# Four heads' maxima transposed together, and second scores three pairs behind the first

**Profile.** The page is one execution under the profiler, slowest core; times in us unless marked ns, Lnnn a source line. Parts: engine busy times, 40 slices in busy tenths (PEclk is TensorE's granted clock), DMA queues, the critical chain, the costliest instruction groups (busy, mean ns, idle before and its releaser), DMA issues. The chain is left out here.

```text
span 3426.6 us, 71326 instructions
## 1 busy us (share of the span) xinstructions
PE 2921.7 (85%) x25734; PEld 2184.7 (64%) x25734; DVE 2334.6 (68%) x8754; ACT 1799.3 (53%) x3579; POOL 872.0 (25%) x878
## 2 busy tenths in 40 slices
PE   2776688888877999999999999999999766899975
PEld 2665456666644666666766666766666554799953
DVE  2555554444575677788777778777778456899998
ACT  0000334444422456665666665666665446788876
POOL 0000430000161122222122222122222128433367
PEclk8667699999977999999999999999999866999987
DMA  7000124443310000000000000000000001466621
GB/s 168 6 9 19 37 86 120 118 117 118 93 45 26 6 11 11 11 11 11 2 11 11 11 11 11 2 11 11 11 11 11 6 5 36 159 198 199 197 61 47
DMA packets 108203, 175.18 MB, mean 51 GB/s; under 512 B 17216, under 2 KB 78176, under 8 KB 107744
## 3 DMA queue, kind: packets, MB, share of 16 engines
q1 hardware_dynamic: 99680, 153.98, 15.5%
q0 software_dynamic: 8192, 16.79, 1.7%
HBM read 131.00 MB, written 26.74 MB: 46 GB/s over the span
## 5 line engine op out<-in xcount | busy, mean ns | idle before, releaser
L268 DVE CUSTOM_DVE_ANT_0 bank<-bank,masks 128x256 f32<-128x256 f32 (+1 forms) x1536 | 504.0, 389 | 142.3 <-PE bank L247 138.7
L247 PE MATMUL bank<-l_kT,l_qT 32*128 32x128 f32 (+1 forms) x3072 | 400.7, 355 | 7.0 <-DVE l_tops L268 2.9
L1975 ACT ACTIVATE l_probsT<-bank 128x768 f32<-128x768 f32 x256 | 207.5, 811 | 373.3 <-PE bank L247 372.3
L1948 POOL TENSOR_TENSOR l_rinv<-l_ssm,w_neg_half 128x8 f32<-128x8 f32 x128 | 209.8, 1639 | 679.3 <-DVE l_ssm L2216 679.2
L247 PE MATMUL bank<-l_qm,l_kT 32*128 32x128 f32 (+1 forms) x3072 | 374.9, 338 | 0.8 <-DVE l_qm L1309 0.7
L147 POOL TENSOR_TENSOR l_rstd<-l_var,w_neg_half 128x2 f32<-128x2 f32 (+1 forms) x58 | 43.2, 746 | 977.7 <-DVE l_var L142 977.7
L247 PEld LDWEIGHTS bank<-l_kT,l_qT 32*128 32x128 f32 x3072 | 224.5, 189 | 92.0 <-issue 49.8
L2587 DVE RECIPROCAL l_rden<-l_den 128x256 f32<-128x256 f32 x128 | 224.0, 1750 | 54.9 <-ACT l_den L2514 54.5
L247 PEld LDWEIGHTS bank<-l_qm,l_kT 32*128 32x128 f32 x3072 | 242.3, 189 | 19.5 <-issue 6.5
L828 POOL DMA_INDIRECT l_back<-sorted_y,l_pos x128 | 124.3, 971 | 496.9 <-DMA sorted_y<-l_y_tile 457.8
L268 DVE DVE_READ_ACCUMULATOR2_ANT l_tops<- 128x1 f32 x1536 | 216.9, 141 | 0.6
(11 more groups left out here) (340 smaller groups left out, 7709.9 us busy)
## 6 DMA issues: line engine op xcount, KB each, us to landing
l_expert<-in_experts SPq DMA_DIRECT2D x72, 768.0 KB, 4.1
l_expert<-in_experts SPq DMA_DIRECT2D x72, 578.0 KB, 3.5
l_x_tile<-sorted_x SPq DMA_DIRECT2D x144, 64.0 KB, 4.1
sorted_y<-l_y_tile SPq DMA_DIRECT2D x144, 64.0 KB, 3.7
l_v_half<-l_v SPq DMA_DIRECT2D x32, 264.0 KB, 3.1
sorted_x<-x_all SPq DMA_DIRECT2D x18, 256.0 KB, 4.2
l_v_half<-l_v SPq DMA_DIRECT2D x32, 132.0 KB, 3.1
x_all<-in_x SPq DMA_DIRECT2D x16, 128.0 KB
```

The costliest lines, as they stand in the source:

```text
L247: lasts.append(pe.matmul(bank[:, at:at + n * P], lhs[:, c * P:(c + 1) * P], rhs[:, x0 * P:(x0 + n) * P], start=not masked, stop=(i == 1 or ...
L268: last = dve.tensor_tensor_reduce(out=two[:, i, keys], in0=two[:, i, keys], in1=mask[:, keys], scale=1.0, scalar=NEG, op0=ALU.add, op1=ALU ...
L1948: pool.tensor_tensor(rinv[:, i, :], ssm[:, i, :], g.neg_half[:, 0:LH], ALU.pow).then_inc(rinv_ready[l], 1)
L1975: Bt.took(act.activation(probsT[:, (j // 2) % 2, 2 * (j % 2):2 * (j % 2) + 2, :], two[:, :, 0:AW], ACT.Exp), rd, use)
```

**Timings so far.**

| what | value |
|---|---|
| time, median of 3 runs | 3440.62 us (3439.36 to 3457.44) |
| the profiled execution: its time, its span | 3428.46 us, 3426.6 us |
| PE busy over the span | 2921.7 us, 85% |
| DVE busy | 2334.6 us, 68% |
| ACT busy | 1799.3 us, 53% |
| POOL busy | 872.0 us, 25% |
| layer 1, expert tiles, 700 to 800 us | PE 82.59, DVE 47.24, ACT 45.07 us busy |
| layer 2, 1300 to 1400 us | PE 98.06, DVE 75.37, ACT 61.81 us busy |

**Reference program.**

```python
# layer 1: causal attention with a linear bias; its experts' part is left out here
scores = jnp.einsum('bhqd,bhkd->bhqk', q, k) / math.sqrt(dh) + alibi   # -inf above the diagonal
attn = jax.nn.softmax(scores, axis=-1)
out = jnp.einsum('bhqk,bhkd->bhqd', attn, v)
# layer 2: the same with a cumulated gate, once as it stands and once flipped in time
scores = q @ k * scale + gc[:, :, :, None] - gc[:, :, None, :]
probs = jax.nn.softmax(jnp.where(causal, scores, -jnp.inf), axis=-1)
x = xn_in + attention(xn) + ffn(xn)        # ffn: layer 1 routed experts, layer 2 the local transformer
```

**Modification.** In both layers the maxima of a group's two pairs (four heads) are transposed at once, after the second pair, and subtracted from all 128 partitions of the queries in one instruction; the second scores of a pair come three steps behind its first scores. In layer 1 the pairs are renumbered so that the two pairs of a group follow each other, the later steps move with them, and outside steps 24 to 105 the first scores are masked on TensorE and reduced by two plain maxima. In layer 2 the order of the banks for the local pairs changes.

```diff
+def dve_max_plain(dve, two, tops, way, mask):
+    s = way["split"]
+    dve.tensor_reduce(tops[:, 0, :], two[:, :, 0:s], AX.X, ALU.max)
+    return dve.tensor_reduce(tops[:, 1, :], two[:, :, s:AW], AX.X, ALU.max)
...
 # layer 1
-            return n // PAIRS, 2 * (n % PAIRS // 4) + n % 2, n // 2 % 2, n % 2
+            return n // PAIRS, n % PAIRS // 2, n % 2, n // 2 % 2
+        def maxima_of(n):
+            return n - 1 if n % 2 == 0 and pair(n - 1) else None
         def sums_of(n):
-            return n - 4 if n % 4 >= 2 and pair(n - 4) else None
+            return n - 5 if n % 2 == 0 and pair(n - 5) else None
         def values_of(n):
-            return n - 3 if n % 4 in (1, 2) and pair(n - 3) else None
+            return n - 4 if n % 2 == 1 and pair(n - 4) else None
+        def by_dve(n):
+            return A0 <= n < A0 + AL
...
                     two = A.fill(pe, n)
-                    jobs += [(two[:, i, :], qT[rows, b % 2, gi, :], kT[rows, b % 2, gi, :], FORWARD["parts"], False)
+                    if not by_dve(n):
+                        pe_masks_two(pe, g, two, g.mask_causal)
+                    jobs += [(two[:, i, :], qT[rows, b % 2, gi, :], kT[rows, b % 2, gi, :], FORWARD["parts"], not by_dve(n))
-                if pair(n - 2):
+                if pair(n - 3):
...
-                if pair(n - 1):
-                    maxima(n - 1)
+                if maxima_of(n) is not None:
+                    maxima(maxima_of(n))
...
-                C.took(dve.tensor_tensor(qm[rows, place, :], qT[rows, of % 2, gi, :], b[rows, 0:S], ALU.subtract), ("maxima", n))
+                C.took(dve.tensor_tensor(qm[:, place, :], qT[:, of % 2, gi, :], b[:, 0:S], ALU.subtract), ("maxima", n))
 # layer 2
-LOCAL_BANKS = dict(zip(ROUND[WPAIRS:], "AABABABA"))
+LOCAL_BANKS = dict(zip(ROUND[WPAIRS:], "AAABABAB"))
-    w = ROUND[t - 2]
+    w, a = ROUND[t - 2], ROUND[t - 3]
-        if w[0] == "wide":
-            uses.append((w, "wide"))
+        if a[0] == "wide":
+            uses.append((a, "wide"))
-        x, y = ROUND[t - 3], ROUND[t - 4]
-        if v[0] == "wide":
-            uses.append((("maxima", v[1]), "wide"))
+        x, y = ROUND[t - 4], ROUND[t - 5]
+        if v[0] == "wide" and v[1] % 2 == 1:
+            uses.append((("maxima", v[1] // 2), "wide"))
...
-                            C.took(dve.tensor_tensor(qm[rows, :], qT[rows, y, gi, :], b[rows, 0:S], ALU.subtract), rd, use)
+                            C.took(dve.tensor_tensor(qm[:, :], qT[:, y, gi, :], b[:, 0:S], ALU.subtract), rd, use)
```

More of the change, by code:

```diff
@@ L972, in layer1 @@
     C0, CL = A0 + AL + 3, 20
-    LAST = NB + 6
+    LAST = NB + 7
     with ExitStack() as ctx:
@@ L1021, in turned_of @@
         def turned_of(n):
-            return n // PAIRS - 1 if n % PAIRS == 4 and n >= PAIRS else None
+            return n // PAIRS - 1 if n % PAIRS == 5 and n > PAIRS else None
         def out_of(n):
-            return n // PAIRS - 1 if n % PAIRS == 5 and n >= PAIRS else None
+            return n // PAIRS - 1 if n % PAIRS == 6 and n > PAIRS else None
         def tiles_at(n):
             return share(TILES, AL, n - A0)
+        def by_dve(n):
+            return A0 <= n < A0 + AL
         c_uses, u_uses = [], [("q", 0, 0), ("q", 0, 1), ("k", 0, 0), ("k", 0, 1), ("v", 0)]
         for n in range(LAST):
-            c_uses += [("maxima", n - 1)] if pair(n - 1) else []
+            c_uses += [("maxima", maxima_of(n))] if maxima_of(n) is not None else []
             c_uses += [("sums", sums_of(n))] if sums_of(n) is not None else []
@@ L1066, in scores @@
                     two = A.fill(pe, n)
-                    jobs += [(two[:, i, :], qT[rows, b % 2, gi, :], kT[rows, b % 2, gi, :], FORWARD["parts"], False)
+                    if not by_dve(n):
+                        pe_masks_two(pe, g, two, g.mask_causal)
+                    jobs += [(two[:, i, :], qT[rows, b % 2, gi, :], kT[rows, b % 2, gi, :], FORWARD["parts"], not by_dve(n))
                              for i, rows in enumerate(rows_of(n))]
-                if pair(n - 2):
-                    b, gi, _, place = of_pair(n - 2)
-                    two = Bt.fill(pe, n - 2)
+                if pair(n - 3):
+                    b, gi, _, place = of_pair(n - 3)
+                    two = Bt.fill(pe, n - 3)
                     pe_masks_two(pe, g, two, g.mask_anti)
-                    C.wait_taken(pe, ("maxima", n - 2))
+                    C.wait_taken(pe, ("maxima", (n - 3) // 2 * 2 + 1))
                     jobs += [(two[:, i, :], kT[rows, b % 2, gi, :], qm[rows, place, :], FORWARD["parts_t"], True)
-                             for i, rows in enumerate(rows_of(n - 2))]
+                             for i, rows in enumerate(rows_of(n - 3))]
                 if jobs:
@@ L1079, in scores @@
                     A.filled(lasts[1], n)
-                if pair(n - 2):
-                    Bt.filled(lasts[-1], n - 2)
+                if pair(n - 3):
+                    Bt.filled(lasts[-1], n - 3)
             def maxima(n):
@@ L1086, in maxima @@
                 for c in range(NC):
-                    last = pe.transpose(b[:, c * P:(c + 1) * P], tops[:, n % 2, c, :, :].rearrange("p h s -> p (h s)"),
+                    last = pe.transpose(b[:, c * P:(c + 1) * P], tops[:, of_pair(n)[3], c, :, :].rearrange("p h s -> p (h s)"),
                                         g.ident[:, :])
@@ L1255, in _ @@
             for n in range(LAST):
-                if pair(n - 2):
-                    probabilities(n - 2)
+                if pair(n - 3):
+                    probabilities(n - 3)
                 if values_of(n) is not None:
@@ L1300, in maxima @@
             def maxima(n):
-                half = of_pair(n)[2]
+                _, _, half, place = of_pair(n)
                 two = A.read(dve, n)
-                A.took(dve_max_two(dve, two, tops[:, n % 2, :, 2 * half:2 * half + 2, DH + 2], FORWARD, g.mask_causal), n)
+                to = tops[:, place, :, 2 * half:2 * half + 2, DH + 2]
+                A.took((dve_max_two if by_dve(n) else dve_max_plain)(dve, two, to, FORWARD, g.mask_causal), n)
             def queries_less_maxima(n):
-                of, gi, half, place = of_pair(n)
+                of, gi, _, place = of_pair(n)
                 b = C.read(dve, ("maxima", n))
-                rows = slice(2 * SLOT * half, 2 * SLOT * (half + 1))
-                C.took(dve.tensor_tensor(qm[rows, place, :], qT[rows, of % 2, gi, :], b[rows, 0:S], ALU.subtract), ("maxima", n))
+                C.took(dve.tensor_tensor(qm[:, place, :], qT[:, of % 2, gi, :], b[:, 0:S], ALU.subtract), ("maxima", n))
             normed = [0]
@@ L1359, in _ @@
                     maxima(n)
-                if pair(n - 1):
-                    queries_less_maxima(n - 1)
+                if maxima_of(n) is not None:
+                    queries_less_maxima(maxima_of(n))
                 if sums_of(n) is not None:
@@ L1475, in ring_uses @@
     if name == "C":
-        x, y = ROUND[t - 3], ROUND[t - 4]
-        if v[0] == "wide":
-            uses.append((("maxima", v[1]), "wide"))
-        else:
+        x, y = ROUND[t - 4], ROUND[t - 5]
+        if v[0] == "wide" and v[1] % 2 == 1:
+            uses.append((("maxima", v[1] // 2), "wide"))
+        elif v[0] == "local":
             uses.append((("turned", *v[1:]), wraps(v, 1)))
@@ L1734, in scores @@
                         pe_masks_two(pe, g, two, (g.mask_anti, g.mask_causal)[y])
-                        C.wait_taken(pe, rd, ("maxima", v[1]))
+                        C.wait_taken(pe, rd, ("maxima", v[1] // 2))
                         jobs += [(two[:, i, :], kT[rows, gi, :], qm[rows, :], (FORWARD, BACKWARD)[y]["parts_t"], True)
@@ L1801, in maxima @@
                         if use[0] == "maxima":
-                            A.wait_taken(pe, rd, ("wide", use[1]))
+                            A.wait_taken(pe, rd, ("wide", 2 * use[1] + 1))
                             b = C.fill(pe, rd, use)
@@ L2105, in maxima @@
                                 y, h = use[1] // PAIRS, 2 * (use[1] % 2)
-                                A.took(dve_max_two(dve, two, tops[:, use[1] % 2, :, h:h + 2, DH + 2],
+                                A.took(dve_max_two(dve, two, tops[:, use[1] // 2 % 2, :, h:h + 2, DH + 2],
                                                    (FORWARD, BACKWARD)[y], (g.mask_causal, g.mask_anti)[y]), rd, use)
@@ L2138, in queries_less_maxima @@
                         if use[0] == "maxima":
-                            j = use[1]
-                            y, gi = j // PAIRS, (j % PAIRS) // 2
+                            y, gi = use[1] // GROUPS, use[1] % GROUPS
                             b = C.read(dve, rd, use)
-                            rows = slice(2 * SLOT * (j % 2), 2 * SLOT * (j % 2 + 1))
-                            C.took(dve.tensor_tensor(qm[rows, :], qT[rows, y, gi, :], b[rows, 0:S], ALU.subtract), rd, use)
```

(1 more changed line is left out.)

**Effect.** The edit saved 4.0% of the run time.

The changed kernel took 3303.86 us (median of 10 runs, 3300.29 to 3315.65) against 3440.70 us before (10 runs): a ratio of 0.9604, 95% interval 0.9582 to 0.9627, or 137 us less. The profiled execution has a span of 3302.9 us against 3426.6, 123.7 us less; that of the kernel before was faster than any of its ten runs. By the first and last instructions of each layer, layer 1 gave 41 us of this (669 to 628) and layer 2 gave 86 (1746 to 1659; from its first to its last gate it is 88, 1618 to 1530). Two layers that the change does not touch moved too: layer 0 was 6 us longer and layer 3 was 3 us shorter.

What follows compares the result with a forecast made beforehand. TensorE was taken to bound layer 2, busy 979.5 us of 1000. Savings of 140 us in layer 2 and 30 in layer 1 gave 3440 - 170 = 3270 us, range 3215 to 3330 us.

Steps and rivals of the forecast that it cites:

- The overlap of the scores saves 8.3 us a round: Layer 2: first and second scores in different row groups cut a round's scores from 25.3 to 17.0 us, 133 us in all.
- Half of the transposes go, 16 at 0.22 us each, 3.5 us a round: Layer 2: TensorE drops 16 transposes a round at 0.22 us each, 56 us in all.
- Three quarters of what TensorE gives up in layer 2 reaches the end, 140 of 189 us: Layer 2: of 189 us leaving TensorE, 140 us count, given new waits on VectorE's maxima and one more ring A stall.
- VectorE's maxima would be the new wait: Layer 2: new waits on VectorE's maxima were expected, though VectorE loses eight subtractions a round; no separate size given.
- Its mean load, forecast at 81%: Layer 2: VectorE would be about 81% busy over some 1400 us.
- The longer lag costs a stall among the local pairs: Layer 2: three local pairs in a row on ring A bring one more stall, some 2 us a round in the slower case.
- the forecast's way to end slower: VectorE waits replace TensorE's layer 2 saving, ring A stalls cost 32 us, masks 18 us: about 3480 us; slower 0.02.
- Layer 1 gives 30 us: Layer 1: fewer transposes (about 28 us) and no values' wait (22.4 us in 350), against 18 us of masks: 30 us counted.
- The masks on TensorE outside that stretch, counted as 18 us: Layer 1: masks for 46 pairs, two of 0.20 us each, cost 18 us.

**Why the prediction was right, and where its sum was off.**

The forecast was 3270 us, 3215 to 3330; measured were 3303.9 against 3440.7 before. The direction and the mechanism held, the saving was 137 us instead of 170. Part of the nearness is luck: the sum had 140 us for layer 2 and 30 for layer 1, and the profiled executions show 88 and 41, so a larger gain in layer 1 covered some of what layer 2 lacked.

The main cause: in layer 2 the first and the second scores of a step now lie in different 32-partition row groups and run side by side, and half of the transposes and subtractions of the maxima are gone; these two together shorten a steady round (one pass over 16 wide and 8 local steps) from 102.67 to 97.82 us. That is 63 us in the 13 steady rounds; the first two rounds and the last gave 25 more, 88 over the layer. In the first round the granted clock differed too (0.79 of full speed before, 0.85 after), and its share is not separated. Neither half of the change does it alone. With the second scores three pairs behind the first (a lag of three) in the kernel before, transposes still pair by pair, the round took 101.21 us and the kernel 3401.9 (ratio 0.990); layer 2 gave 33 us. With the maxima of four heads at once but a lag of four, which puts both scores into the same row groups again, the round took 103.62 us and the kernel 3425.3 (ratio 0.993), layer 1's gain included. Layer 1 gave 41 us.

- *The overlap of the scores saves 8.3 us a round.* Right: 8.10 (24.54 to 16.44 us, counted from each start to the next), and a step's list of first and second scores took 0.94 us, as forecast from layer 1. The Trainium skill, TensorEngine Tiling (Array Packing), under Key Properties, says that different tiles can load weights and multiply in parallel; the trace agrees, with the second scores starting 0.02 us after the first.
- *Half of the transposes go, 16 at 0.22 us each, 3.5 us a round.* Nearly: 2.95. The busy time of the group divided by its count was taken for the price; from start to start a transpose cost 0.16 us before.
- *Three quarters of what TensorE gives up in layer 2 reaches the end, 140 of 189 us.* This term was too large: it is where the sum was off. Of 11.05 us a round that left scores and transposes (8.10 and 2.95), 4.85 reached the steady round, 44%. 3.76 came back as idle time that the trace shows, 2.03 of it ahead of the masks, where TensorE waits for VectorE's maxima to free ring A, the buffer that holds the first scores of one pair (0.27 us a round before, 2.30 after). Another 2.43 came back as longer distances between starts in the other TensorE work.
- *VectorE's maxima would be the new wait.* Right in kind. Taking the maximum over fewer keys in the changed kernel, 3.7 us a round less of VectorE, brought the changed kernel's ratio from 0.9604 to 0.9519 and cut that wait from 30.0 to 11.5 us in 1300 us. Taking 2.9 us a round off VectorE's norms instead cut the round by 1.21 us, though the whole kernel's time could not show it; the same edit left the round before the change as it was (102.67 us). So VectorE did not hold the round before and holds part of it now. Its mean load, forecast at 81%, was no measure of that: it was 75% to 76% busy before and after, while the wait for it grew from 0.27 to 2.30 us a round.
- *The longer lag costs a stall among the local pairs.* Present: the forecast's way to end slower had some 2 us a round for it, and the runs give about 1.75. The last seven steps of a round, all local, grew from 30.14 to 33.04 us. One more list of second scores lies there now, estimated at 1.15 us (0.75 for half of a 1.5 us list, 0.40 for its masks), which leaves 1.75 us as a real cost. Set against this cost, the rest of the round saved 3.20 us with the lag of three alone, 0.82 with four heads at once and a lag of four (whose own cost is 1.76), and 6.60 with both halves of the change. That both together save more than the sum of the two is measured. Why is not shown: that the engines hold each other up in turn, so that relieving one leaves the other in the way, is a reading that fits the runs in which only VectorE was relieved.
- *Layer 1 gives 30 us.* Measured 41. While the expert tiles run it gave 33 us: the values no longer wait for a subtraction (24.6 us to none, of which 9.6 came back as a longer wait for `l_vs`), and 82 pairs make half of the transposes. No run took the parts of layer 1's change one by one. The masks on TensorE outside that stretch, counted as 18 us, did not show as a loss, but what they cost stays open. The steps behind the tiles became 7.4 us shorter (100.6 to 93.2), at a granted clock of 0.82 before and 0.93 after; where two other runs had nearly the same clock there, the old layer 1 took 98.0 us (0.86, with the norms lighter in layer 2) and the new one 96.2 (0.87, with the order of layer 2's scores changed). The steps ahead of the tiles ran faster until they met a wait of 10.9 us for the first tile's data.

The forecast's way to end slower, that waits on VectorE eat all that TensorE gives up, did not come about with the whole change; the lag of three alone came nearest to it, with 1.46 us of 8.1 left in a steady round. Its sum was also wrong: 32 us of stalls and 18 of masks on top of 3440 make 3490 us, not 3480.

Not settled: what the 2.43 us a round of longer distances between starts are. They appear with the lag of three alone too (2.07 us). The profile models the ends of matmuls, so a wait that is over before the modelled end shows as no idle time and would look like this, but no run took them away. ScalarE's table loads are not the cause: with the gelu replaced by an identity ScalarE was busy 9.8 us a round less, and the round was 0.19 us shorter.

**What to carry to other kernels.**

When one engine is 98% busy, what it gives up is worth its full length only until the next engine's turn on a single shared buffer ends last. Here 11.05 us a round given up were worth 4.85. Look for the wait that is already there at a few tenths of a us, and price the change step by step, not by the mean load. Two reliefs can be worth little one by one and more together, as here (33 us gained and 19 lost in layer 2 one by one, 88 gained together), so test the pair before giving one up. A layer that already has the new arrangement is a good price list for the operation itself, and says nothing of how much of it reaches the end.

**What the runs showed of the hardware that was not expected.**

- Matmuls of different row groups started out of the program's order. With all first scores issued ahead of all second scores, the second ones started 0.03 us after the first and 0.29 us before the 256-wide first scores that stand ahead of them in the program, and the list took 0.88 us instead of 0.87 when interleaved. The Trainium skill, TensorE: Matmul & The Clock Gate, under The mechanism in the part on packing small matmuls, says that matmuls start and end strictly in the program's order and only weight loads are pulled ahead; the starts recorded here do not agree, and the measurement decides. On the ends this run says nothing, since the profile models them.
- Some 10 us a round of ScalarE, most of it table loads of 1.28 us, could be left out in this kernel with a gain of 0.19 us a round.
